# One-head aggregation of a graph layer: rows gathered by blocks of 256 edges into a ring of 37 blocks, weighted rows in a ring of their own

## The chip, the cores and the metric

The kernel runs on one core of a Trainium2 chip. The metric is the device time of one execution in microseconds (us), smaller is better. Before the change it is 3248.41 us, the median of three runs (3247.21 to 3250.48).

## What is computed

Two layers of a graph network work on 3125 nodes with 256 features and 50,000 edges that are sorted by destination. Each layer joins a graph attention, a linear attention and a mixture of experts. Layer 1 runs two graph convolutions, the first with 4 heads of 128 features, the second with one head of 256. The change is in the second. Cut to it, the reference is:

```python
h = (x @ W2).reshape(N, 1, 256)
e = leaky_relu(a_src[src] + a_dst[dst], 0.2)
e = exp(e - segment_max(e, dst)[dst])
alpha = e / segment_sum(e, dst)[dst]
msg = h[src] * alpha[:, :, None]
out = segment_sum(msg, dst)
```

The hard part on the chip is `h[src]`, a gather of 50,000 rows, and the sum by destination, which is done as a matmul with one-hot matrices.

## The kernel before

The edges are padded to 196 blocks of 256 (`NB`, `EB`, `SUB` = 2 halves of 128). The nodes are 25 tiles of 128 (`NT`). As the edges are sorted, a merged walk over blocks and tiles has 196 + 24 = 220 windows (`W`): a window is one block together with one tile of destinations, and a block that reaches over a border between tiles stands in two windows or more. `K.window` holds the tile of each window, so the block of window w is w less its tile. `K.src_col` holds the sources by windows: a block in two windows is gathered twice, and edges outside the window's tile have a one-hot row of zeros.

Stages follow one another with a barrier between them (its records have line 121). The one-head pass has three: the scores (`edge_scores_l1`, "score_h1", 2309 to 2480 us), the softmax over destinations (`segment_softmax`, "soft_h1", to 2507) and the aggregation (`aggregate`, "sum_h1", to 2907). The trace drops digits of such names: score_h, soft_h, sum_h.

A gathered row is 257 float32 numbers. A gather is one indirect DMA that POOL issues for 128 rows. Of the 220 windows 66 are staged (`STAGED`, w % 10 in 2, 5, 8): their rows are gathered ahead during the scores (58 windows, `EARLY`) and the softmax (8) by `gather_rows` (L1092), and stored in DRAM (`K.kept2`) by `store_rows` (L1102). In the aggregation SP loads them back (L1520) into 3 places, and POOL gathers the other 154 windows, 308 gathers (L1532), into 7 places.

For each window the engines of the aggregation do this:

- ACT makes the one-hot matrices three windows ahead (`one_hot`, L1539 twice and L1544), waits for the rows and puts three further columns behind them (L1554).
- DVE waits for the rows and multiplies them by the attention weight in place (`message`, L1587, 128x514 float32).
- PE multiplies one-hot by rows (L1573): 2 matmul calls of 128x259 float32, which the profile shows as 4 records.
- DVE adds the result to the tile of the accumulator (`add`, L1596). Which tile is known only at run time: a register is loaded from `K.window` for it (L1592). This has records of DVE's sequencer, marked DVEq: a register operation for the address, TENSOR_LOAD, register operations, SEQ_ASSERT.

A gather place comes free when the matmul of its window is done (`s_sum`). DVE runs a loop of 10 turns with 20 windows each (L1604) and an unrolled last turn; the message of window w + 2 stands ahead of the addition of window w. The other engines' code is unrolled.

```python
def message(i, j):
    w = i * J + j
    sem, at, per_turn = landed[j]
    dve.wait_ge(sem, i * per_turn + at)
    ...
def add(i, j):
    w = i * J + j
    window = dve.value_load(K.window[0:1, bass.ds(w, 1)], min_val=0, max_val=NT - 1)
    dve.wait_ge(s_sum, w + 1)
    dve.wait_ge(s_acc, w + 1)
```

The change also touches the linear attention of layer 0 (`linear_attention_l0`, "mix0", 102 to 264 us). There POOL issues 104 other gathers (L756), SP stores what they bring (L742, L744), and PE, ACT and DVE compute keys and values.

## Time and profile before

| | us |
|---|---|
| median of the runs | 3248.41 |
| the profiled execution | 3251.05 |
| its span in the profile | 3249.5 |
| mix0 stage | 102 to 264 |
| score_h1 stage | 2309 to 2480 |
| soft_h1 stage | 2480 to 2507 |
| sum_h1 stage | 2507 to 2907 |

| engine | busy us in the whole span | share |
|---|---|---|
| PE | 2236.9 | 69% |
| DVE | 2059.2 | 63% |
| POOL | 1710.4 | 53% |
| ACT | 1245.7 | 38% |

The shares are means over some twenty stages with different limits. The mean granted clock of TensorE was 0.801 of full speed over the span. In the rows further down, idle time ahead of an operation stands in brackets with what ended it; "issue" means that the profile shows nothing that the engine waited for.

### The profile page before, as it was taken

How to read it: one execution, taken by the hardware profiler on the slowest of the kernel's cores; microseconds unless marked ns; L12 is line 12 of the kernel's file. 1: busy time of each engine (PE TensorE's matmuls, PEld its weight loads, DVE VectorE, ACT ScalarE, POOL GpSimd, SP SyncE). 2: the span in 40 equal slices, each digit the busy share in tenths (PEclk: the TensorE clock that was granted, in tenths of full speed). 3: DMA queues.
4: the chain of work that ended last, by engine and by line, in shares of the span. 5: the costliest groups of instructions: out<-in, count | busy, mean ns of one | idle time of the engine just before them, and what ended most of it. 6: DMA issues, size and time to landing. Idle time of an engine off the chain costs nothing. (4 is left out here: it accounts for less than half of the span.)

```text
span 3249.5 us, 49670 instructions
## 1 busy us (share of the span) xinstructions
PE 2236.9 (69%) x10992; PEld 1507.9 (46%) x10993; DVE 2059.2 (63%) x3849; ACT 1245.7 (38%) x3616; POOL 1710.4 (53%) x1802
## 2 busy tenths in 40 slices
PE   3635878767997389948674799997662677654693
PEld 2322333334555356535563677776451444433341
DVE  7487777787888343452676788887592566665221
ACT  3223333326775211234001566775201667652010
POOL 1586777733554301132454877774466777751213
PEclk9866787778999599979766899998755998985555
DMA  4768898874885278835996788886896555530444
GB/s 140 205 182 230 262 262 261 261 229 142 218 218 156 103 257 285 260 93 193 364 394 201 239 272 275 282 279 166 243 305 177 148 146 149 149 104 23 131 152 131
DMA packets 456712, 673.21 MB, mean 207 GB/s; under 512 B 67155, under 2 KB 333837, under 8 KB 456002
## 3 DMA queue, kind: packets, MB, share of 16 engines
q1 hardware_dynamic: 334017, 357.96, 35.9%
q0 software_dynamic: 87248, 263.43, 27.3%
q10 hardware_dynamic: 35296, 50.06, 4.3%
q8 instruction: 64, 1.05, 0.1%
q14 instruction: 87, 0.70, 0.1%
HBM read 494.85 MB, written 177.80 MB: 207 GB/s over the span
## 5 line engine op out<-in xcount | busy, mean ns | idle before, releaser
L1532 POOL DMA_INDIRECT xn<-table,src_col x572 | 590.8, 1033 | 180.9 <-issue 154.1
L1573 PE MATMUL sum_h_ps<-xn,sum_h_hot 128*128 128x261 f32 (+1 forms) x1936 | 527.6, 416 | 186.3 <-DVE xn L1587 142.3
L1573 PEld LDWEIGHTS sum_h_ps<-xn,sum_h_hot 128*128 128x128 f32 x1936 | 371.8, 202 | 334.8 <-DVE xn L1587 242.5
L1092 POOL DMA_INDIRECT arena_a<-table,src_col x264 | 265.3, 1005 | 276.4 <-issue 187.0
L978 POOL DMA_INDIRECT arena_b<-table,src_col x336 | 318.5, 948 | 111.7 <-issue 110.8
L1587 DVE TENSOR_TENSOR xn<-xn,al 128x514 f32<-128x514 f32 (+1 forms) x352 | 243.9, 693 | 163.4 <-DMA xn<-table,src_col 159.6
L1596 DVE TENSOR_TENSOR arena_a<-arena_a,sum_h_ps 128x522 f32 (+1 forms) x440 | 246.3, 560 | 60.8 <-issue 41.1
L1706 PE MATMUL sum_ps<-xn,sum_hot 128*128 128x264 f32 x880 | 246.1, 407 | 31.6 <-DVE arena_a L1729 12.6
L1689 POOL TENSOR_TENSOR xn<-xn,al 128x264 f32<-128x264 f32 x220 | 155.2, 707 | 173.0 <-DMA xn<-edge_h 170.6
L999 PE MATMUL score_ps_hd<-arena_a,score_hot 128*128 x1320 | 244.8, 337 | 0.0
L1009 ACT ACTIVATE xn<-score_ps_en 128x512 f32<-128x512 f32 x220 | 131.4, 597 | 291.1 <-PE score_ps_en L995 288.9
L1706 PEld LDWEIGHTS sum_ps<-xn,sum_hot 128*128 128x128 f32 x880 | 152.2, 191 | 125.3 <-issue 86.9
L995 PE MATMUL score_ps_en<-enc_rows,score_attr 30*128 30x256 bf16 x440 | 103.4, 323 | 122.3 <-DVE xn L1037 77.2
L999 PEld LDWEIGHTS score_ps_hd<-arena_a,score_hot 128*128 128x128 bf16 x1320 | 131.1, 113 | 95.5 <-issue 63.1
L1040 DVE TENSOR_REDUCE al<-xn 128x528 f32 (+1 forms) x220 | 154.7, 703 | 32.8 <-DVE xn L1037 31.9
L756 POOL DMA_INDIRECT xn<-table,src_col x104 | 124.2, 1194 | 85.7 <-issue 84.9
L1558 ACT ACTIVATE xn<-xn,al 128x129 f32<-128x129 f32 x528 | 167.3, 388 | 0.0
L1573 PE MATMUL sum_h_ps<-arena_b,sum_h_hot 128*128 128x261 f32 x704 | 166.3, 383 | 0.5 <-issue 0.5
L1037 DVE TENSOR_TENSOR xn<-xn,score_ps_hd 128x528 f32<-128x528 f32 x220 | 153.4, 697 | 16.2 <-PE score_ps_hd L999 14.2
L1554 ACT ACTIVATE xn<-al 128x4 f32<-128x4 f32 (+1 forms) x352 | 71.3, 203 | 234.9 <-DMA xn<-table,src_col 234.1
L1539 ACT ACTIVATE sum_h_away<-iota_row,rel_col 128x128 f32<-128x128 f32 x440 | 149.1, 386 | 11.5 <-DVE sum_h_one L1599 11.5
L2051 POOL DMA_DIRECT2D y_slots<-al x32 | 28.4, 888 | 223.2 <-DVE al L2027 223.1
(516 smaller groups left out, 4631.2 us busy)
## 6 DMA issues: line engine op xcount, KB each, us to landing
xn<-edge_h SPq DMA_DIRECT2D x220, 264.0 KB, 3.2
edge_h<-arena_b SPq DMA_DIRECT2D x84, 528.0 KB
arena_b<-kept SPq DMA_DIRECT2D x66, 516.0 KB, 5.5
xn_t<-edge_rows SPq DMA_DIRECT2D x110, 256.0 KB, 4.6
score_h_hot<-hots SPq DMA_DIRECT2D x220, 128.0 KB
kept<-arena_a ACTq DMA_DIRECT2D x40, 516.0 KB, 8.6
xn<-kept SPq DMA_DIRECT2D x66, 257.0 KB
arena_a<-in_f_w SPq DMA_DIRECT2D x16, 1024.0 KB, 8.6
```

The source lines that it names most:

```text
L978: pool.indirect_dma_start(rows[:, q, k, :], None, K.table0[:, :], bass.IndirectOffsetOnAxis(ap=K.src_col[:, g * GS + k:g * GS + k + 1], ax ...
L999: ins = pe.matmul(ps_hd[:, m, s, 0:D + H], lhsT=hot[:, q, edges[s]], rhs=near[:, window, c, :], start=(c == 0), stop=(c == 2))
L1037: dve.tensor_tensor(prod[:, m, :].rearrange("p (s d) -> p s d", s=SUB), enc[:, m, :].rearrange("p (s d) -> p s d", s=SUB), ps_hd[:, m, :, ...
L1040: dve.tensor_reduce(al[:, bass.ds(w * SUB, SUB), :], prod[:, m, :].rearrange("p (s h r) -> p s h r", s=SUB, h=H), AX, ALU.add).then_inc(s_ ...
L1092: pool.indirect_dma_start(rows[:, q, s, :], None, table, bass.IndirectOffsetOnAxis(ap=K.src_col[:, w * SUB + s:w * SUB + s + 1], axis=0)). ...
L1532: pool.indirect_dma_start(rows[w][:, s, 0:RW], None, table, bass.IndirectOffsetOnAxis(ap=K.src_col[:, w * SUB + s:w * SUB + s + 1], axis=0 ...
L1558: ins = act.activation(cols, cols, ACT.Copy, scale=al[:, w * SUB + 1, h:h + 1])
L1573: ins = pe.matmul(ps[:, u, b, 0:part], lhsT=hot[:, w % QH, s, :], rhs=rows[w][:, s, b * part:(b + 1) * part], start=(s == 0), stop=(s == S ...
L1587: dve.tensor_tensor(view, view, al[:, bass.ds(w * SUB, HALF), :].rearrange("p s h -> p (s h)").unsqueeze(2).broadcast_to([P, HALF * H, RW ...
L1596: dve.tensor_tensor(out, out, ps[:, j % U2, :, 0:part], ALU.add).then_inc(s_acc, 1)
L1689: pool.tensor_tensor(view, view, al[:, bass.ds(w * SUB + 1, 1), :].rearrange("p s h -> p (s h)").unsqueeze(2).broadcast_to([P, H, R]), ALU ...
L1706: ins = pe.matmul(ps[:, u, 0:ROW0], lhsT=hot[:, q, s, :], rhs=rows[:, q, s, :], start=(s == 0), stop=(s == SUB - 1))
```

## The change

The one-head pass gathers each block once, whatever the number of its windows. `K.src_block` holds the sources by blocks; it is made in mix0 from `K.src_s` by one DMA, a conversion on DVE, four transposes on PE and a copy. Two further rows of `K.window` are made there by DVE: for each window the place of its block in a ring of 37 (`AT_SLOT`, the block modulo 37) and the number of blocks that must have landed (`AT_COUNT`, the block plus 1).

The units that are gathered ahead are 59 blocks in place of 66 windows: 52 in the scores stage and 7 in the softmax. The aggregation of the one-head pass is a function of its own, `aggregate_blocks`. POOL gathers 137 blocks, 274 gathers, into the ring. From block 37 on it waits until the block that was there before is used (`s_ready`, counted by DVE's messages); it also waits for the gather eight blocks ago. SP loads the staged blocks, six blocks ahead, waits for every block in order and counts them in `s_block`. DVE loads place and count of a window into registers, waits for `s_block` to reach the count, and writes the weighted rows to a ring of their own (`message_rows`, 5 places). ACT writes its three columns there and waits for a place, not for the rows. PE reads from `message_rows`. The four-head pass keeps the old function.

So that the ring of 37 blocks has room, `arena_a`, `xn` and `xn_t` become parts of one tile `K.wide`; their sizes stay.

```diff
-EARLY = {H1: 56, 1: 58}
+EARLY = {H1: 56, 1: 52}
+STAGED_BLOCKS = [b for b in range(NB) if b % 10 in (2, 5, 8)]
+RING = 37
+AT_SLOT, AT_COUNT = 32, 64
...
+        HB = NB // 2
+        block_i = flat[0:HB, 0:2 * EB].rearrange("p (c e) -> p c e", c=2)
+        block_f = flat[0:HB, 2 * EB:4 * EB].rearrange("p (c e) -> p c e", c=2)
+        ahead = flat[:, 4 * EB:4 * EB + W]
+        index = flat[:, 5 * EB:5 * EB + W]
+        laps = flat[:, 6 * EB:6 * EB + W]
...
+            sp.dma_start(block_i.bitcast(I32), K.src_s.rearrange("(c p) e -> p c e", c=2)).then_inc(s_block, 16)
...
+            pool.iota(index, [[1, W]], base=0, channel_multiplier=0, allow_small_or_imprecise_dtypes=True).then_inc(s_index, 1)
...
+            pe.wait_ge(s_cast, 1)
+            for c in range(2):
+                for k in range(SUB):
+                    ins = pe.transpose(ps_m[:, 0, (c * SUB + k) * HB:(c * SUB + k + 1) * HB], block_f[:, c, k * P:(k + 1) * P], K.ident[0:HB, 0:HB])
+            ins.then_inc(s_cols, 1)
...
+            dve.wait_ge(s_block, 16)
+            dve.tensor_copy(block_f, block_i.bitcast(I32)).then_inc(s_cast, 1)
+            dve.wait_ge(s_index, 1)
+            far = slice(0, P)
+            step(dve.tensor_copy(ahead[far], K.window[far, :]))
+            step(dve.tensor_tensor(index[far], index[far], ahead[far], ALU.subtract))
+            dve.tensor_scalar(K.window[AT_COUNT:AT_COUNT + 32, :], index[AT_COUNT:AT_COUNT + 32], 1.0, None, ALU.add)
+            step(dve.tensor_scalar(laps[far], index[far], float(RING), None, ALU.is_ge))
+            for lap in range(2, (NB - 1) // RING + 1):
+                step(dve.scalar_tensor_tensor(laps[far], index[far], float(lap * RING), laps[far], ALU.is_ge, ALU.add))
+            step(dve.scalar_tensor_tensor(K.window[AT_SLOT:AT_SLOT + 32, :], laps[AT_SLOT:AT_SLOT + 32], -float(RING), index[AT_SLOT:AT_SLOT + 32], ALU.mult, ALU.add))
+            dve.wait_ge(s_cols, 1)
+            step(dve.tensor_copy(K.src_block[:, :].rearrange("e (c p k) -> e c p k", c=2, k=SUB),
+                                 ps_m[:, 0, 0:NB * SUB].rearrange("e (c k p) -> e c p k", c=2, k=SUB)))
...
-def gather_rows(pool, K, table, rows, windows, s_free):
+def gather_rows(pool, K, column, table, rows, units, s_free):
 
     Q = rows.shape[1]
-    for n, w in enumerate(windows):
+    for n, unit in enumerate(units):
         q = n % Q
         if n >= Q:
             pool.wait_ge(s_free[q], 16 * (n // Q))
         for s in range(SUB):
             pool.indirect_dma_start(rows[:, q, s, :], None, table,
-                                    bass.IndirectOffsetOnAxis(ap=K.src_col[:, w * SUB + s:w * SUB + s + 1], axis=0)).then_inc(K.gath[q], 16)
+                                    bass.IndirectOffsetOnAxis(ap=column[:, unit * SUB + s:unit * SUB + s + 1], axis=0)).then_inc(K.gath[q], 16)
...
-            gather_rows(pool, K, table, held, STAGED[first:early], s_free)
+            gather_rows(pool, K, K.src_block if H == 1 else K.src_col, table, held, staged[first:early], s_free)
...
+def aggregate_blocks(prog, K, table, kept, acc, extra):
+    RW, X = D + 1, extra.shape[2]
+    QM, QH, U2, QS, LEAD, AHEAD, J = 5, 5, 4, 4, 6, 3, J1
+    with Stage(prog, "sum_h1") as st:
+        al = K.al[:, 0:WS].rearrange("p (s h) -> p s h", h=1)
+        home = NT * acc.shape[2]
+        home += home % 2
+        ring = K.wide[:, home:home + RING * SUB * RW].rearrange("p (q s r) -> p q s r", q=RING, s=SUB)
+        at = WSP * 3
+        message_rows = K.al[:, at:at + QM * SUB * (RW + X)].rearrange("p (q s r) -> p q s r", q=QM, s=SUB)
+        hot = st.sbuf("hot", [P, QH, SUB, P])
+        away = st.sbuf("away", [P, 2, SUB, P])
+        one = st.sbuf("one", [P, 1])
+        ps = st.psum("ps", [P, U2, 512])
+        s_gath, gathered = K.gath, list(K.gathered)
+        QG = len(s_gath)
+        s_rows = [st.sem(f"rows{q}") for q in range(QS)]
+        s_block, s_ready, s_act, s_sum, s_acc, s_one, s_away = (st.sem(n) for n in ("block", "ready", "act", "sum", "acc", "one", "away"))
+        direct = [b for b in range(NB) if b not in STAGED_BLOCKS]
+        landed = {}
+        for n, b in enumerate(direct):
+            landed[b] = (s_gath[n % QG], gathered[n % QG] + 16 * SUB * (n // QG + 1))
+        for n, b in enumerate(STAGED_BLOCKS):
+            landed[b] = (s_rows[n % QS], 16 * (n // QS + 1))
+        def free_after(b):
+            return b - RING + NT
+        block = st.block()
+        @block.sync
+        def _(sp):
+            n = 0
+            for b in range(NB):
+                while n < len(STAGED_BLOCKS) and STAGED_BLOCKS[n] <= b + LEAD:
+                    at = STAGED_BLOCKS[n]
+                    if at >= RING:
+                        sp.wait_ge(s_ready, free_after(at))
+                    sp.dma_start(ring[:, at % RING, :, :], kept[n * EB:(n + 1) * EB, :].rearrange("(s p) r -> p s r", p=P)).then_inc(s_rows[n % QS], 16)
+                    n += 1
+                sp.wait_ge(*landed[b])
+                sp.sem_inc(s_block, 1)
+        @block.gpsimd
+        def _(pool):
+            st.clear_stale(pool)
+            for n, b in enumerate(direct):
+                if b >= RING:
+                    pool.wait_ge(s_ready, free_after(b))
+                if n >= QG:
+                    pool.wait_ge(s_gath[n % QG], gathered[n % QG] + 16 * SUB * (n // QG))
+                for k in range(SUB):
+                    pool.indirect_dma_start(ring[:, b % RING, k, :], None, table,
+                                            bass.IndirectOffsetOnAxis(ap=K.src_block[:, b * SUB + k:b * SUB + k + 1], axis=0)).then_inc(s_gath[n % QG], 16)
+        @block.scalar
+        def _(act):
+            def one_hot(w):
+                for k in range(SUB):
+                    ins = act.activation(away[:, w % 2, k, :], K.iota_row[:, :], ACT.Abs, bias=K.rel_col[:, w * SUB + k:w * SUB + k + 1], scale=-1.0)
+                ins.then_inc(s_away, 1)
+                if w >= QH:
+                    act.wait_ge(s_sum, w - QH + 1)
+                act.wait_ge(s_away, w + 1)
+                act.activation(hot[:, w % QH, :, :], away[:, w % 2, :, :], ACT.Relu, bias=one[:, 0:1], scale=-1.0).then_inc(s_act, 1)
+            act.wait_ge(s_one, 1)
+            for w in range(AHEAD):
+                one_hot(w)
+            for w in range(W):
+                if w + AHEAD < W:
+                    one_hot(w + AHEAD)
+                if w >= QM:
+                    act.wait_ge(s_sum, w - QM + 1)
+                act.activation(message_rows[:, w % QM, :, RW:RW + X], extra[:, w * SUB:(w + 1) * SUB, :], ACT.Copy).then_inc(s_act, 1)
+        @block.tensor
+        def _(pe):
+            for w in range(W):
+                pe.wait_ge(s_ready, w + 1)
+                pe.wait_ge(s_act, min(2 * W, 2 * (w + 1) + AHEAD))
+                if w >= U2:
+                    pe.wait_ge(s_acc, w - U2 + 2)
+                for k in range(SUB):
+                    ins = pe.matmul(ps[:, w % U2, 0:RW + X], lhsT=hot[:, w % QH, k, :], rhs=message_rows[:, w % QM, k, :],
+                                    start=(k == 0), stop=(k == SUB - 1))
+                ins.then_inc(s_sum, 1)
+        @block.vector
+        def _(dve):
+            def message(i, j):
+                w = i * J + j
+                slot = dve.value_load(K.window[AT_SLOT:AT_SLOT + 1, bass.ds(w, 1)], min_val=0, max_val=RING - 1)
+                count = dve.value_load(K.window[AT_COUNT:AT_COUNT + 1, bass.ds(w, 1)], min_val=1, max_val=NB)
+                dve.wait_ge(s_block, count)
+                dve.tensor_tensor(message_rows[:, j % QM, :, 0:RW], ring[:, slot, :, :],
+                                  al[:, bass.ds(w * SUB, SUB), :].broadcast_to([P, SUB, RW]), ALU.mult).then_inc(s_ready, 1)
+            def add(i, j):
+                w = i * J + j
+                window = dve.value_load(K.window[0:1, bass.ds(w, 1)], min_val=0, max_val=NT - 1)
+                dve.wait_ge(s_sum, w + 1)
+                dve.wait_ge(s_acc, w + 1)
+                dve.tensor_tensor(acc[:, window, :], acc[:, window, :], ps[:, j % U2, 0:RW + X], ALU.add).then_inc(s_acc, 1)
+            dve.memset(one[:, :], 1.0).then_inc(s_one, 1)
+            dve.memset(acc, 0.0).then_inc(s_acc, 1)
+            message(0, 0)
+            message(0, 1)
+            turns = W // J
+            with aligned(dve, 0, turns - 1) as i:
+                for j in range(J):
+                    message(i + (j + 2) // J, (j + 2) % J)
+                    add(i, j)
+            for j in range(J):
+                if j + 2 < J:
+                    message(turns - 1, j + 2)
+                add(turns - 1, j)
+            dve.wait_ge(s_acc, W + 1)
+        for q in range(QG):
+            K.gathered[q] += 16 * SUB * len(range(q, len(direct), QG))
...
-        aggregate(prog, K, f"sum_h{H}", H, RW, table, kept, acc, keep)
+        if H == H1:
+            aggregate(prog, K, f"sum_h{H}", H, RW, table, kept, acc, keep)
+        else:
+            aggregate_blocks(prog, K, table, kept, acc, keep)
...
-        K.xn = prog.sbuf("xn", [P, NT, D])
-        K.xn_t = prog.sbuf("xn_t", [P, 2, NPAD])
+        K.wide = prog.sbuf("wide", [P, NT * 526 + NT * D + 2 * NPAD])
+        K.arena_a = K.wide[:, 0:NT * 526]
+        K.xn = K.wide[:, NT * 526:NT * (526 + D)].rearrange("p (t d) -> p t d", t=NT)
+        K.xn_t = K.wide[:, NT * (526 + D):].rearrange("p (k n) -> p k n", k=2)
...
+        K.src_block = prog.sbuf("src_block", [P, NB * SUB], I32)
...
```

## Rows read from the trace of the kernel before

**Rows 1.** Windows view, aggregation: length, each engine's busy us (operations), clock, DMA, GB/s.
```profile
2507.00:2907.20 400.20, 273.78 (x880) 173.43 (x880) 244.04 (x442) 273.17 (x880) 300.04 (x308) 0.90 0.53 145
```

**Rows 2.** View of waits, 2514 to 2905 us: total us, times, longest.
```profile
DVE xn L1587 <- DMA xn<-table,src_col: 109.3, 110, 2.9
...
POOL xn L1532 <- issue: 81.3, 267, 0.3
```

**Rows 3.** Timeline of POOL (start, us, operation, [idle before]): ends of three stages.
```profile
2472.57 0.95 POOL L1092 DMA_INDIRECT arena_a<-table,src_col  x1 [0.31 <-issue]
...
2480.49 0.94 POOL L1092 DMA_INDIRECT arena_a<-table,src_col  x1 [6.98 <-issue]
...
2500.26 0.94 POOL L1092 DMA_INDIRECT arena_a<-table,src_col  x1 [0.30 <-issue]
...
2507.93 0.94 POOL L1532 DMA_INDIRECT xn<-table,src_col  x1 [6.72 <-POOLq L121]
...
2900.53 0.94 POOL L1532 DMA_INDIRECT xn<-table,src_col  x1 [0.30 <-issue]
```

**Rows 4.** POOL's aggregation gathers by line: ns min/median/max, first and last; landing.
```profile
L1532 POOL DMA_INDIRECT xn<-table,src_col x308: 940/946/2472, 2507.9 to 2900.5; - x154
...
DMA to landing us min/median/max: 2.8/3.2/4.2
```

**Rows 5.** Timelines of DVE and ACT: last operations of scores and softmax.
```profile
2447.54 0.42 DVE L1291 TENSOR_TENSOR x<-x,score_h_ps_t 128x256 f32<-128x256 f32 x1 [0.44 <-PE score_h_ps_t L1220]
...
2495.26 0.58 ACT L1429 ACTIVATE al<-last_col 128x440 f32<-128x440 f32 x1
```

**Rows 6.** Timeline of DVE with its rows landed: three additions.
```profile
2528.40 0.42 DVE L1596 TENSOR_TENSOR arena_a<-arena_a,sum_h_ps 128x259 f32 x1 [0.23 <-issue]
...
2529.48 0.43 DVE L1596 TENSOR_TENSOR arena_a<-arena_a,sum_h_ps 128x259 f32 x1
...
2530.64 0.42 DVE L1596 TENSOR_TENSOR arena_a<-arena_a,sum_h_ps 128x259 f32 x1
```

**Rows 7.** By line, DVE's sequencer, 2527.3 to 2528.5: one register load.
```profile
L1592 DVEq FUSED_REGOPS  x2: 53/122/190, 2527.5 to 2527.9; - x2
...
L1592 DVEq TENSOR_LOAD <-window x1: 305/305/305, 2527.6 to 2527.6; - x1
...
L1592 DVEq SEQ_ASSERT  x1: 23/23/23, 2528.2 to 2528.2; - x1
...
L1594 DVEq EVENT_SEMAPHORE  x1: 21/21/21, 2528.2 to 2528.2; - x1
```

**Rows 8.** Timeline of DVE, unrolled turn: additions alone; the loads' assertions by line.
```profile
2905.89 0.42 DVE L1596 TENSOR_TENSOR arena_a<-arena_a,sum_h_ps 128x259 f32 x1 [0.41 <-PE sum_h_ps L1573]
...
2906.72 0.42 DVE L1596 TENSOR_TENSOR arena_a<-arena_a,sum_h_ps 128x259 f32 x1 [0.40 <-PE sum_h_ps L1573]
...
L1592 DVEq SEQ_ASSERT  x2: 23/23/23, 2905.6 to 2906.5; - x2
```

**Rows 9.** Timeline of ACT, not held: one window to the next.
```profile
2523.81 0.51 ACT L1544 ACTIVATE sum_h_hot<-sum_h_away,sum_h_one 128x256 f32<-128x256 f32 x1
...
2525.09 0.51 ACT L1544 ACTIVATE sum_h_hot<-sum_h_away,sum_h_one 128x256 f32<-128x256 f32 x1
```

**Rows 10.** Windows view, PE full at its low clock, two windows.
```profile
2599.67:2602.50 2.83, 2.83 (x8) 2.08 (x7) 2.33 (x5) 2.06 (x8) 2.22 (x3) 0.53 0.40 115
```

**Rows 11.** By line, turns of DVE's loop in both passes.
```profile
L1604 DVEq COMPARE_BRANCH  x22: 41/56/69, 1806.7 to 2874.2; - x22
```

**Rows 12.** Timeline of DVE, first three messages of the aggregation.
```profile
2513.95 2.06 DVE L1587 TENSOR_TENSOR xn<-xn,al 128x514 f32<-128x514 f32 x3
```

**Rows 13.** Stage mix0: gathers by line; timelines of DVE's and SP's last.
```profile
L756 POOL DMA_INDIRECT xn<-table,src_col x104: 942/946/3492, 103.0 to 258.0; - x104
...
259.63 0.98 DVE L890 SCALAR_TENSOR_TENSOR enc_rows<-mix_enc_parts,mix_part_is,enc_rows 30x256 bf16<-30x256 bf16 x2
...
261.45 0.61 SPq L744 DMA_DIRECT2D arena_a<-xn  x1
```

More of the change, by code:

```diff
@@ L711, in linear_attention_l0 @@
         rest = st.sbuf("rest", [P, NT, H0])
+        HB = NB // 2
[4 more added lines that the diff above has]
+        laps = flat[:, 6 * EB:6 * EB + W]
+        s_block, s_index, s_cast, s_cols = (st.sem(n) for n in ("block", "index", "cast", "cols"))
         s_encw, s_round, s_rest, s_lower, s_low = (st.sem(n) for n in ("encw", "round", "rest", "lower", "low"))
@@ L1149, in edge_scores_l1 @@
         first, early = FIRST[H], EARLY[H]
+        staged = STAGED_BLOCKS if H == 1 else STAGED
         L = WSP // C * P
@@ L1326, in segment_softmax @@
         s_free = [st.sem(f"free{q}") for q in range(KQ)]
-        early, late = (EARLY[H], len(STAGED) - EARLY[H]) if table is not None else (0, 0)
+        staged = STAGED_BLOCKS if H == 1 else STAGED
+        early, late = (EARLY[H], len(staged) - EARLY[H]) if table is not None else (0, 0)
         if late:
@@ L1356, in _ @@
             if late:
-                gather_rows(pool, K, table, held, STAGED[early:], s_free)
+                gather_rows(pool, K, K.src_block if H == 1 else K.src_col, table, held, staged[early:], s_free)
         @block.tensor
@@ L2261, in _ @@
             st.clear_stale(pool)
-            gather_rows(pool, K, K.table1, held, STAGED[0:FIRST[H1]], s_free)
+            gather_rows(pool, K, K.src_col, K.table1, held, STAGED[0:FIRST[H1]], s_free)
         def context(pe, t):
@@ L2897, in build @@
         K.edge_h0 = prog.dram("edge_h0", [W * EB, ROW0])
-        K.arena_a = prog.sbuf("arena_a", [P, NT * 526])
         K.arena_b = prog.sbuf("arena_b", [P, NT * H0 * (DH0 + 1)])
@@ L2912, in build @@
         K.kept1 = prog.dram("kept1", [len(STAGED) * EB, H1 * (DH1 + 1)])
-        K.kept2 = prog.dram("kept2", [len(STAGED) * EB, D + 1])
+        K.kept2 = prog.dram("kept2", [len(STAGED_BLOCKS) * EB, D + 1])
         width = H1 * (DH1 + 1) + H1 + 1
```

## The prediction

> **What bounds the kernel now.** The change acts on the one-head aggregation of layer 1, so I read first the view by windows for that stage (2507 to 2907 us): of 400 us POOL is busy 300.0, PE 273.8, ACT 273.2 and DVE 244.0 [rows 1]. No engine is full, so the busy share doesn't name the bound; the view of waits does. DVE waits 109.3 us for gathered rows to land, and POOL waits for nobody: its idle time is 267 pauses of 0.3 us ahead of a gather ("issue") [rows 2]. POOL issues 308 gathers, 940 to 946 ns each [rows 4], with a pause of 0.30 us: from the first at 2507.93 to the last at 2900.53 that is 392.6 us over 307 steps, 1.28 us each [rows 3]. So the issue of gathers paces this stage: 220 windows, 70% of them gathered here, 2 gathers each.
>
> The same engine ends the two stages before. In the scores stage DVE, which works behind PE there, is through at 2448, POOL issues until 2473.5, and the next stage's first gather comes at 2480.49 [rows 3, 5]. In the softmax ACT's last operation ends at 2495.84 and POOL's last gather at 2501.2 [rows 3, 5].
>
> The second thing to read is how near the next engine is. Where DVE has its rows it runs from one addition to the next in 1.08 and 1.16 us [rows 6]. ACT's cycle, unheld, is 1.28 us (2523.81 to 2525.09) [rows 9]. PE at its low clock (0.53 granted, so about the 1.2 GHz level) took 2.83 us for 8 matmul records, two windows: 1.42 us a window [rows 10]. The stage runs at 400/220 = 1.82.
>
> **What DVE's cycle is made of.** Its engine needs 0.69 + 0.42 = 1.11 us for a message and an addition, but the records of its sequencer show as much work. One load of a register from SBUF (L1592) is four records: register operations 53 ns, the load 305, register operations 190, the assertion 23, in all 571 ns; they begin at 2527.5 and the semaphore step behind them comes at 2528.2 [rows 7]. So one load holds the sequencer for some 0.72 us, pauses between the records in it. With an address that is known ahead (the last turn, unrolled) the first record is missing: I take 0.64. There DVE's additions come 0.83 us apart although one takes 0.42 [rows 8]. The rows name PE, whose matmuls had ended last, but the load's assertion comes at 2905.6 and 2906.5, 0.2 to 0.3 us ahead of each addition, and the next load can't start before the addition is issued: I read the 0.83 as the load with its steps, which holds back the engine's next operation.
>
> A rule of the Trainium skill speaks against the change: DMA: Bandwidth & Descriptors, section Latency and other measured facts, gives tensor_load a floor of some 600 ns. This trace has 571 ns of records and some 0.72 us in all [rows 7]. By the page's figure two more loads would be 1.2 us a window; an estimate from it is a cycle of 1.08 + 1.2 + 0.07 = 2.35 us and a total near 3352.
>
> **The change, part by part.**
>
> Gathers. By blocks there are 196 x 2 = 392 gathers, by windows 440: 48 fewer. The scores stage gathers 52 units for 58: 12 gathers x 1.25 (0.95 and the pause of 0.30) = 15.0 us less, all of it on the path, since the others end at 2448 and POOL would end at 2458.5. The softmax gathers 7 units for 8: 2 x 1.25 = 2.5; POOL would still end at 2498.7, behind ACT's 2495.84. Both go off the time: -17.5 us. In the aggregation 274 gathers for 308 would be -34 x 1.28 = -43.5 us if POOL still paced it. The two waits ahead of a block (ring place, gather eight blocks ago) are met long before: 16 gathers are 20 us, a landing takes 3.2 [rows 4]; and the pause is 0.30 with or without a wait, so they cost nothing while the ring has room.
>
> DVE. Each message now loads the ring place and the count of blocks into registers before it is issued. That is two loads more on the sequencer of DVE, in all 220 windows. I see nothing in the trace that would hide them: a load stands in program order ahead of the message that uses it, behind it stand the addition (with a load of its own), and PE and ACT wait for both. The cycle of the loop becomes 1.08 + 2 x 0.72 = 2.52, and I add 0.07 for the wait on a register's value and the ring's address, which replace a wait on a constant: the semaphore step ahead of the addition is such a step, 21 ns and its pauses [rows 7]. So 2.59 us, against 1.82 now and 1.11 of the engine's own work. At this cycle PE (1.42 at the low clock) and ACT (1.28) stay hidden, and POOL, at 1.75 us a block, runs ahead until the ring holds it.
>
> The stage: from its start at 2507.2 to the first message 6.8 us (the accumulator's memset, under which the first messages' loads lie), then two messages: 8.1 [rows 12]. 200 windows in the loop x 2.59 = 518. Ten turns of the loop: branch, counter and restart, 40 to 69 ns records with pauses [rows 11], 0.3 each, now in the open: 3. The last turn, unrolled: 18 x (0.83 + 2 x 0.64 + 0.07) = 39.2, and two additions without a message, 1.7. Sum 570.0 us. Before, the last addition ended at 2907.14 [rows 8], so 399.9 us. The stage grows by 170.1.
>
> Bounds of the new cycle, which no row shows. Below: the address step saved in both loads and no further step, 1.08 + 2 x 0.64 = 2.36; the stage is then 523, the total 3354. Above: the slower of the two cycles, 1.16, and 0.15 for the steps of ring address and register wait, 2.75; stage 605, total 3436. I take 2.59: the two loads are the same instruction as the one in [rows 7], on the same engine and the same tile.
>
> SP now passes on each landing to one semaphore, one block after the other: a hop more, under 0.2 us by the steps of a sequencer [rows 7], in the path of a block but not of the rate, and DVE is late anyway. The messages go to a ring of their own with the same shapes: 0. ACT no longer waits for rows: 0. 59 loads of staged blocks for 66: 0, they are hidden.
>
> Early stage (attention of layer 0), where indices and places are made. POOL issues 104 gathers there from 103.0 to 258.0 and ends it (SP stores until 262.1, DVE's last step ends at 260.6) [rows 13]. A new iota stands ahead of the gathers: some 0.3. One more DMA stands first in SP's queue, and PE's first matmuls stand behind the conversion of the indices and four transposes: up to 2 us on PE and the DVE chain behind it, of which 1.5 lie under POOL's end. I take +0.5 (0 to 3). The transposes and about eleven small operations of DVE fall in its first wait of that stage.
>
> **Sum.** 3251.05 (profiled execution; span 3249.5) + 0.5 - 17.5 + 170.1 = 3404.1. The median of the runs is 2.6 below the profiled one: 3401.5, so 3402.
>
> **The rivals.** (a) The loads hide. If the sequencer can run them under its engine's work, or an adjacent pair costs little, POOL goes on pacing: 3251.05 + 0.5 - 17.5 - 43.5 - 2.6 = 3188, faster. The point at which this decides is a DVE cycle of under 1.6 us (350/220), that is both loads together under 0.5. For it: DVE now idles 0.7 us a window, and in the loop as it is the load is hidden. Against: idle time of 0.7 doesn't hold 1.44, and the additions in the last turn stand 0.83 apart. 9%. (b) The pair overlaps, so that it costs one load: cycle 1.87, stage 414.5, +14.6: 3246, no difference. Against: load and assertion of one are in order [rows 7]. 4%. (c) It is worse than forecast: a turn of the loop grows by some 160 records (40 loads of four), and if each of ten turns had to wait for instructions as long as a DMA lands (3.2), the 32 us would give 3434, with the long cycle above 3450. The page shows no such wait now. 6%. (d) Between (b) and the forecast's lower bound, the register operations of the two loads are run together: with a cycle of 2.1 us the stage is 65 longer, 3297. 3%. That the change doesn't do what it says would be seen in 308 gathers; I give it nothing of its own.
>
> **How the numbers follow.** The forecast's own range, 3354 to 3436, has 78%. With a few us on each side for the early stage and for (c), 3345 to 3440 should hold 8 in 10. What can be told from no change is about 0.2%, 6.5 us. Faster: (a) and a part of (b), 10%. Same: most of (b), 3%. Slower: 87%.
>
> **What would show it.** Right: 660 loads of registers on DVE in this stage for 220; additions in the loop 2.5 to 2.7 us apart; DVE's waits "issue" and not gathered rows; POOL with waits for DVE's messages, its last gather far ahead of the stage's end; PE and ACT waiting for DVE; the stage some 570 us; the gathers in the scores stage ended 15 us earlier. Wrong: additions under 1.9 us apart, DVE still waiting for landings; or a pause at each turn of the loop; or the early stage longer by over 3 us.

## The result, and the profile after

The kernel with the change takes 3517.67 us (median of 8 runs, 3513.27 to 3525.16), the kernel before 3249.84 beside it: a ratio of 1.0826 (95% interval 1.0812 to 1.0839). That is slower, as forecast, but by 268 us for 153, and above the forecast's range of 3345 to 3440. The profiled execution took 3512.11 us with a span of 3510.6.

The page after: busy sums, granted clock, and two groups of the stage (line, engine, operation | busy us, mean ns | idle ahead and what ended it).

```profile
PE 2410.0 (69%) x10996; PEld 1585.5 (45%) x10997; DVE 2070.3 (59%) x3860; ACT 1235.6 (35%) x3616; POOL 1664.3 (47%) x1755
...
PEclk9757787779995999787779999966555555555555
...
L1738 PE MATMUL sum_h_ps<-al,sum_h_hot 128*128 128x259 f32 x880 | 459.0, 677 | 233.2 <-DVE al L1749 233.2
...
L1718 ACT ACTIVATE sum_h_hot<-sum_h_away,sum_h_one 128x256 f32<-128x256 f32 x220 | 111.6, 507 | 408.4 <-PE sum_h_ps L1738 408.2
```

The same stage by windows, and its waits (total us, times, longest):

```profile
2487.00:3169.70 682.70, 459.04 (x880) 258.21 (x880) 251.88 (x442) 261.25 (x880) 262.72 (x274) 0.50 0.28 76
```

```profile
DVE al L1749 <- issue: 317.6, 210, 2.1
POOL wide L1706 <- DVE al L1749: 257.9, 111, 11.1
PE sum_h_ps L1738 <- DVE al L1749: 232.6, 217, 17.5
DVE wide L1757 <- issue: 97.8, 216, 0.7
...
DVE al L1749 <- SPq L1695: 10.9, 7, 1.9
DVE wide L1757 <- PE sum_h_ps L1738: 0.5, 1, 0.5
```

The stage lasts 682.7 us, for 400.2 in [rows 1], with the same DVE operations (251.9 us busy for 244.0). POOL and PE wait for DVE now, ACT for PE behind it, and DVE hardly for anybody: 318 us ahead of messages and 98 ahead of additions are "issue". Its 109 us of waiting for rows [rows 2] have shrunk to 11 (SP's count). The granted clock was 0.50 over the stage (the 1.2 GHz level), with 217 waits of PE for DVE in 220 windows. PE's 459 us stay hidden all the same: DVE waited 0.5 us in all for PE.

Timeline of DVE in the loop, and by line the register loads of one window (ns min/median/max):

```profile
2601.52 0.42 DVE L1757 TENSOR_TENSOR wide<-wide,sum_h_ps 128x259 f32 x1 [0.45 <-issue]
2603.60 0.69 DVE L1749 TENSOR_TENSOR al<-wide,al 128x514 f32 x1 [1.66 <-issue]
2604.75 0.42 DVE L1757 TENSOR_TENSOR wide<-wide,sum_h_ps 128x259 f32 x1 [0.46 <-issue]
2606.68 0.69 DVE L1749 TENSOR_TENSOR al<-wide,al 128x514 f32 x1 [1.50 <-issue]
```

```profile
L1754 DVEq TENSOR_LOAD <-window x1: 530/530/530, 2603.7 to 2603.7; - x1
...
L1746 DVEq TENSOR_LOAD <-window x1: 315/315/315, 2604.9 to 2604.9; - x1
...
L1747 DVEq TENSOR_LOAD <-window x1: 521/521/521, 2605.6 to 2605.6; - x1
```

Of each window's 3.1 us the engine works 1.11 and stands 2. Three loads follow one another: the tile's from 2603.7, the ring place's from 2604.9, the count's from 2605.6. The middle one takes 315 ns, near the 305 of [rows 7]; the other two take 521 and 530. By line from 2500 to 3130 us (the last two rows, over the whole stage, are the branches and steps of the loop):

```profile
L1746 DVEq TENSOR_LOAD <-window x203: 305/313/328, 2501.7 to 3129.7; - x102
...
L1747 DVEq TENSOR_LOAD <-window x202: 517/521/533, 2502.5 to 3127.6; - x101
...
L1754 DVEq TENSOR_LOAD <-window x203: 517/524/536, 2500.6 to 3128.6; - x102
...
L1764 DVEq COMPARE_BRANCH  x11: 41/56/80, 2494.6 to 3118.5; - x11
L1764 DVEq FUSED_REGOPS  x10: 85/85/99, 2495.1 to 3056.5; - x10
```

From the first loop step at 2495.1 to the tenth at 3056.5 are 9 turns of 20 windows: 561.4/180 = 3.12 us a window. I call this the cycle below and read it the same way in each run.

### The profile page after: what moved, and what is told of

It reads as the page before. It is cut to its first block and busy times, and to the rows that moved or that the text cites. A ratio compares the mean times of both kernels' runs of the same rounds, so it can differ in the third digit from the quotient of the medians.

```text
span 3510.6 us, 51737 instructions
## 1 busy us (share of the span) xinstructions
PE 2410.0 (69%) x10996; PEld 1585.5 (45%) x10997; DVE 2070.3 (59%) x3860; ACT 1235.6 (35%) x3616; POOL 1664.3 (47%) x1755
## 5 line engine op out<-in xcount | busy, mean ns | idle before, releaser
L1738 PE MATMUL sum_h_ps<-al,sum_h_hot 128*128 128x259 f32 x880 | 459.0, 677 | 233.2 <-DVE al L1749 233.2
L1738 PEld LDWEIGHTS sum_h_ps<-al,sum_h_hot 128*128 128x128 f32 x880 | 258.2, 324 | 433.7 <-DVE al L1749 391.9
L1706 POOL DMA_INDIRECT wide<-table,src_block x274 | 262.7, 959 | 314.5 <-DVE al L1749 257.9
L1565 POOL DMA_INDIRECT wide<-table,src_col x264 | 290.7, 1101 | 80.7 <-issue 72.7
L1606 PE MATMUL sum_h_ps<-wide,sum_h_hot 128*128 128x261 f32 x1056 | 250.9, 388 | 50.4 <-ACT wide L1591 30.3
L1866 PE MATMUL sum_ps<-wide,sum_hot 128*128 128x264 f32 x880 | 246.6, 406 | 31.1 <-DVE wide L1889 11.4
L1030 PE MATMUL score_ps_hd<-wide,score_hot 128*128 x1320 | 241.8, 333 | 0.0
L1606 PEld LDWEIGHTS sum_h_ps<-wide,sum_h_hot 128*128 128x128 f32 x1056 | 197.8, 191 | 96.1 <-issue 36.1
L1849 POOL TENSOR_TENSOR wide<-wide,al 128x264 f32<-128x264 f32 x220 | 156.3, 711 | 170.4 <-DMA wide<-edge_h 167.2
L1123 POOL DMA_INDIRECT wide<-table,src_col x132 | 139.6, 1058 | 194.9 <-issue 129.3
L1591 ACT ACTIVATE wide<-wide,al 128x129 f32<-128x129 f32 x528 | 167.2, 388 | 0.0
```

The source lines that it names most:

```text
L1030: ins = pe.matmul(ps_hd[:, m, s, 0:D + H], lhsT=hot[:, q, edges[s]], rhs=near[:, window, c, :], start=(c == 0), stop=(c == 2))
L1565: pool.indirect_dma_start(rows[w][:, s, 0:RW], None, table, bass.IndirectOffsetOnAxis(ap=K.src_col[:, w * SUB + s:w * SUB + s + 1], axis=0 ...
L1591: ins = act.activation(cols, cols, ACT.Copy, scale=al[:, w * SUB + 1, h:h + 1])
L1606: ins = pe.matmul(ps[:, u, b, 0:part], lhsT=hot[:, w % QH, s, :], rhs=rows[w][:, s, b * part:(b + 1) * part], start=(s == 0), stop=(s == S ...
L1706: pool.indirect_dma_start(ring[:, b % RING, k, :], None, table, bass.IndirectOffsetOnAxis(ap=K.src_block[:, b * SUB + k:b * SUB + k + 1], ...
L1738: ins = pe.matmul(ps[:, w % U2, 0:RW + X], lhsT=hot[:, w % QH, k, :], rhs=message_rows[:, w % QM, k, :], start=(k == 0), stop=(k == SUB - 1))
```

## The experiments

**The loads' price.** Theory T1: a load that reads the other half of the partitions (0 to 63 or 64 to 127) than the load before it takes 0.52 us for 0.30. The ring place stands on partition 32, the count on 64, the tile on 0, so two of three cross. T2: a load is slow when the load before it was not on partition 0. T3: a load is slow when it follows soon on another, wherever it reads.

The first four runs are one execution each. The differences of time read from them, from 104 us up, are far above the 12 us between the shortest and the longest of the changed kernel's eight.

The first leaves out the count's load. DVE waits for as many blocks as the window's number plus 1, which is up to 24 more than it needs; SP adds the missing 24 once all blocks have landed.

```diff
-                count = dve.value_load(K.window[AT_COUNT:AT_COUNT + 1, bass.ds(w, 1)], min_val=1, max_val=NB)
-                dve.wait_ge(s_block, count)
+                dve.wait_ge(s_block, w + 1)
...
+            sp.sem_inc(s_block, W - NB)
```

> The changed kernel without the load of the count: SP raises its counter by 24 more at the end, and the message of window w waits for w + 1 blocks, a number known without a load. Theory (DVE's sequencer carries the loads one after the other): the loop's cycle of 3.11 us loses one load with its steps, some 0.86 us, and becomes 2.25; about 3320 us. What makes two of the three loads take 525 ns in place of 305 is open. (T1) A load is slow when it goes over from partitions 0 to 63 to partitions 64 to 127 or back: then the loads left, on partitions 0 and 32, are both near 305 ns, the cycle is 2.03 and the time about 3275. (T2) A load is slow when the one before it was not on partition 0: then the tile's load stays at 525, and the time is about 3320. Rival (TensorE at its low clock, busy 2.09 us a window, or the landings through SP bound it): the time stays at 3512.

Measured: 3267.75 us. By line, the two loads left and the loop's steps:

```profile
L1747 DVEq TENSOR_LOAD <-window x220: 299/302/349, 2485.4 to 2922.9; - x110
...
L1754 DVEq TENSOR_LOAD <-window x220: 296/304/325, 2494.7 to 2925.3; - x110
...
L1764 DVEq FUSED_REGOPS  x10: 85/85/99, 2493.5 to 2855.2; - x10
```

With nothing on partition 64 both loads are short, the tile's too, which nothing was done to. T2 falls: the tile's load follows one on partition 32 and takes 304 ns. The cycle is 361.7/180 = 2.01. One load gone took away 1.11 us: 0.44 for the two crossings, which leaves 0.67 for itself with its steps. That is an estimate, as DVE waits 26.5 us for blocks here in the 340 us from 2510 to 2850.

The second keeps all three loads and puts place and count on partition 0, beside the tile.

```diff
-                slot = dve.value_load(K.window[AT_SLOT:AT_SLOT + 1, bass.ds(w, 1)], min_val=0, max_val=RING - 1)
-                count = dve.value_load(K.window[AT_COUNT:AT_COUNT + 1, bass.ds(w, 1)], min_val=1, max_val=NB)
+                slot = dve.value_load(K.where[0:1, bass.ds(w, 1)], min_val=0, max_val=RING - 1)
+                count = dve.value_load(K.where[0:1, bass.ds(w + W, 1)], min_val=1, max_val=NB)
```

> The changed kernel with ring places and counts in a tile of their own on partition 0, so that all three loads of a window read partition 0. T1 and T2: every load is near 305 ns, the cycle falls by 0.44 to about 2.67 us and the time to about 3415. Rival (T3: what slows a load is how soon it follows another, wherever it reads): two of three stay at 525 ns and the time at 3512.

Measured: 3413.09 us.

```profile
L1746 DVEq TENSOR_LOAD <-where x220: 299/305/317, 2495.3 to 3068.7; - x110
...
L1747 DVEq TENSOR_LOAD <-where x220: 298/302/327, 2496.0 to 3069.3; - x110
...
L1754 DVEq TENSOR_LOAD <-window x220: 297/306/322, 2505.3 to 3071.7; - x110
...
L1764 DVEq FUSED_REGOPS  x10: 85/85/99, 2503.4 to 2977.6; - x10
```

T3 falls: all three loads are short, though they follow one another as before. The cycle is 474.2/180 = 2.63, where the prediction had 2.59, and the time 3413 for its 3402. How much of that is luck is told further down. The granted clock was still 0.56 here (2487 to 3073 us), and the cycle fell by 0.49: TensorE at its low clock didn't set it.

The third moves the words to partitions 64 and 96 (`AT_SLOT, AT_COUNT = 64, 96`); now the ring place must be the slow one, and the count the fast one.

> The changed kernel with the ring places on partition 64 and the counts on partition 96 (they are on 32 and 64 in the changed kernel). Both theories give the same time, 3512, and differ in which load is fast. T1 (going over between the halves 0 to 63 and 64 to 127): ring place 525, count 305, tile 525 ns. T2 (the load after one that was not on partition 0): ring place 305, count 525, tile 525 ns.

Measured: 3520.91 us.

```profile
L1746 DVEq TENSOR_LOAD <-window x217: 309/524/544, 2499.1 to 3168.0; - x109
...
L1747 DVEq TENSOR_LOAD <-window x217: 304/308/322, 2499.9 to 3168.8; - x109
...
L1754 DVEq TENSOR_LOAD <-window x215: 516/523/536, 2508.9 to 3169.6; - x108
```

T1 holds: 0 to 64 slow, 64 to 96 fast, 96 to 0 slow. The exceptions in the first row fit it too: the two loads of 309 and 310 ns (2504.1 and 2507.2) belong to messages that stand right behind another message, with no addition and no load of a tile between, so they go from 96 to 64. What in the chip makes the crossing dear is not shown by these runs.

**The loads alone.** The kernel before with two unused loads of the tile ahead of each one-head message, nothing else of the change:

```diff
+                if by_act:
+                    for _ in range(2):
+                        dve.value_load(K.window[0:1, bass.ds(w, 1)], min_val=0, max_val=NT - 1)
                 sem, at, per_turn = landed[j]
```

> The kernel before, with its gathers, ring and waits, plus two loads from partition 0 ahead of each message of the one-head aggregation; their values aren't used. Theory: the cycle is 1.08 + 2 x 0.72 = 2.52 us, the stage some 555 us for 400, the time about 3405. If loads hid under the engine's work or the waits for rows, 3251. If each further load took 525 ns, the cycle would be 2.96 and the time 3500.

Measured: 3378.70 us, 129 above the kernel before on that chip. The added loads, from 2520 to 2780, and the loop's steps:

```profile
L1586 DVEq TENSOR_LOAD <-window x214: 297/304/315, 2520.4 to 2778.2; - x107
```

```profile
L1607 DVEq FUSED_REGOPS  x10: 85/85/99, 2510.1 to 2947.2; - x10
```

The cycle is 437.1/180 = 2.43. The loads slow the kernel without blocks, ring or SP's counting. The forecast for it was 26 us too high: there a load costs (2.43 - 1.08)/2 = 0.67, not 0.72.

**One word for three.** Place, tile and what is left of the count are packed into one word, unpacked by register shifts (the tile of the first two windows of a turn is still loaded for the addition). One load a window, as before the change:

```diff
-                slot = dve.value_load(K.window[AT_SLOT:AT_SLOT + 1, bass.ds(w, 1)], min_val=0, max_val=RING - 1)
-                count = dve.value_load(K.window[AT_COUNT:AT_COUNT + 1, bass.ds(w, 1)], min_val=1, max_val=NB)
-                dve.wait_ge(s_block, count)
+                word = dve.value_load(K.where[0:1, bass.ds(w, 1)], min_val=0, max_val=1024 * RING - 1)
...
+                dve.wait_ge(s_block, w + 1 + left)
```

> The changed kernel with one load in place of three: ring place, tile and the number of blocks are packed in one word on partition 0, which the message loads and takes apart with shifts and masks; the addition uses the tile from the register (in 2 windows of 20, at the turn of the loop, it loads it as before). Theory (the loads were the whole loss): DVE's cycle is 1.08 us plus some 0.3 for taking the word apart, 1.4, below what the gathers allow (274 x 1.28 = 350 us, 1.59 a window), so POOL paces the stage again and the time is 3190 to 3200, faster than before by about 1.7%. If taking apart costs over 0.6 us, DVE paces it still: cycle 1.8, time about 3245. If something else of the change (the hop through SP, the ring, TensorE's clock) costs as well, the time lies above 3250.

Measured: 3233.16 us, ratio 0.9947 (0.9930 to 0.9963). It beats both kernels, the one before by 0.5%, yet is 33 to 43 us above the 3190 to 3200 expected. Two things stand behind that: POOL's gathers had grown, and DVE's cycle where nothing holds it is 1.62 us for the 1.4 expected. The same kernel was measured a second time, on the chip of the run that follows:

> e5_packed once more, on the chip of e7_packed_scalar, for the comparison of the two: 3233 us, within 4 us, and 0.995 of the kernel before.

It gave 3234.91, ratio 0.9958 (0.9942 to 0.9973). Its gathers and the loop's steps by line, timelines of POOL and DVE over the same stretch, and the group of its messages from 2520 to 2800:

```profile
L1708 POOL DMA_INDIRECT wide<-table,src_block x274: 942/980/2451, 2486.9 to 2877.1; - x137
...
L1770 DVEq FUSED_REGOPS  x10: 85/85/99, 2494.3 to 2821.0; - x10
```

```profile
2699.99 1.32 POOL L1708 DMA_INDIRECT wide<-table,src_block  x1 [0.30 <-issue]
2701.61 1.32 POOL L1708 DMA_INDIRECT wide<-table,src_block  x1 [0.31 <-issue]
...
2706.48 0.95 POOL L1708 DMA_INDIRECT wide<-table,src_block  x1 [0.30 <-issue]
```

```profile
2699.79 0.70 DVE L1755 TENSOR_TENSOR al<-wide,al 128x514 f32 x1 [0.59 <-issue]
...
2701.41 0.69 DVE L1755 TENSOR_TENSOR al<-wide,al 128x514 f32 x1 [0.59 <-issue]
...
2706.68 0.69 DVE L1755 TENSOR_TENSOR al<-wide,al 128x514 f32 x1 [0.99 <-SPq L1697]
```

```profile
L1755 DVE TENSOR_TENSOR al<-wide,al 128x514 f32 x154 | 107.1, 695 | 114.5 <-issue 60.7 <-SPq L1697 53.8
```

The gather at 2699.99 starts 0.20 us after the start of a message (2699.79) and takes 1.32 us; the next does the same. The one at 2706.48 starts 0.20 before its message and takes 0.95. A stretched gather ends some 0.8 us after the message does (2701.31 and 2700.49). The timelines of the whole stage from 2490 us on bear this out: 132 of the 133 gathers over 1.0 us start 0.05 to 0.51 us after the start of a message and end 0.80 to 0.84 after its end, and the 32 that start under an addition are all short. And 1.32 + 0.30 = 1.62 is also DVE's cycle here where nothing holds it, so the two can stay in step for gathers on end. From the first gather to the last are 390.2 us over 273 steps, 1.43 each for 1.25. DVE's own waits are shared between its sequencer (60.7 us of "issue") and rows (53.8): each engine holds the other at times.

The Trainium skill bears on this: SBUF — State Buffer, section Who interferes with whom, states that a DVE instruction with two inputs in SBUF contends with a GpSimd instruction that reads SBUF. The trace agrees for a multiplication of two SBUF tensors against an indirect DMA (0.95 us becomes 1.32), and the gathers that start under an addition, which has one input in PSUM, stay at 0.95.

Two runs test it. In the first each message is two operations with one tensor input each, and the weight as the scalar of a partition:

```diff
-                dve.tensor_tensor(message_rows[:, j % QM, :, 0:RW], ring[:, slot, :, :],
-                                  al[:, bass.ds(w * SUB, SUB), :].broadcast_to([P, SUB, RW]), ALU.mult).then_inc(s_ready, 1)
+                for k in range(SUB):
+                    ins = dve.tensor_scalar(message_rows[:, j % QM, k, 0:RW], ring[:, slot, k, :],
+                                            al[:, bass.ds(w * SUB + k, 1), 0], None, ALU.mult)
+                ins.then_inc(s_ready, 1)
```

> e5_packed with each message (one tensor_tensor that reads two tensors from SBUF, 0.67 us) written as two tensor_scalar operations with one tensor input each and the weight as the scalar of its partition. Theory S: POOL's gathers in e5_packed last 1132 ns in the mean for 946 because a gather that starts while DVE reads two tensors from SBUF stands until DVE is done, so the two share something. Then most of the 274 gathers are back at 946 ns (mean under 1000), POOL's cycle is 1.25 us a gather again, and the time is 3185 to 3205. Rival M: it is the traffic into memory (DVE writes the same bytes beside the landings) or the queue that is full; then the mean stays over 1080 ns and the time within 6 us of e5_packed, at 3230 to 3240. Rival U: shorter operations hold POOL for a shorter time only: a mean between 1000 and 1080 ns and 3205 to 3230.

Measured: 3250.70 us, ratio 1.0006 (0.9991 to 1.0021).

```profile
L1708 POOL DMA_INDIRECT wide<-table,src_block x274 | 263.6, 962 | 94.2 <-issue 75.8
```

```profile
2600.26 0.62 DVE L1756 TENSOR_SCALAR al<-wide,al 128x257 f32 x2 [0.83 <-issue]
```

```profile
L1772 DVEq FUSED_REGOPS  x10: 85/85/99, 2501.7 to 2842.1; - x10
```

Most gathers are short again (mean 962 ns for 1124), as theory S had it, but its time missed by 46 us: DVE's cycle went from 1.82 (326.7/180) to 340.4/180 = 1.89. In the timeline DVE is idle 0.83 us ahead of a message for 0.59, with "issue"; that the second operation's register steps fill the difference is argued and not shown. So the edit took the stretch from the gathers and gave DVE a longer cycle.

The second keeps one operation and its steps, and moves the weights to PSUM once:

```diff
+            dve.tensor_copy(ps_al[:, 0:WS], al[:, :, 0]).then_inc(s_al, 1)
...
-                                  al[:, bass.ds(w * SUB, SUB), :].broadcast_to([P, SUB, RW]), ALU.mult).then_inc(s_ready, 1)
+                                  ps_al[:, bass.ds(w * SUB, SUB)].rearrange("p (s h) -> p s h", h=1).broadcast_to([P, SUB, RW]), ALU.mult).then_inc(s_ready, 1)
```

> e5_packed with the 440 weights of each partition copied to a bank of PSUM once (about 0.5 us, at the start of the stage), from where the messages read them: DVE then reads one tensor from SBUF and one from PSUM, in one operation with the same steps of its sequencer, which e7_packed_scalar couldn't keep. Theory S (a message with two SBUF inputs holds back a gather that starts under it): mean of the 274 gathers under 980 ns, the commonest distance of DVE's additions 1.62 us as before, the stage 20 to 28 us shorter than 411, and 3203 to 3218 us. Rival M (the bytes that DVE writes, or anything else of the message, hold the gather): mean over 1080 ns and 3230 to 3240. Rival D (DVE's sequencer with its 1.62 us a window sets the pace in any case, as it does at 1.80 in e7_packed_scalar): gathers short, and the time over 3225.

Measured: 3213.87 us, ratio 0.9893 (0.9876 to 0.9909), inside the 3203 to 3218 that theory S expected, and the fastest kernel of this study. By line, with the group of its messages from 2500 to 2800:

```profile
L1710 POOL DMA_INDIRECT wide<-table,src_block x274: 942/949/958, 2488.5 to 2830.5; - x137
```

```profile
L1757 DVE TENSOR_TENSOR al<-wide,sum_h_ps_al 128x514 f32 x175 | 120.9, 691 | 114.9 <-issue 76.1 <-SPq L1699 38.8
```

```profile
L1774 DVEq FUSED_REGOPS  x10: 85/85/99, 2495.9 to 2805.9; - x10
```

No gather is over 958 ns, though 107 of them start under a message, and they come 342.0/273 = 1.25 us apart. The message writes the same bytes and takes as long (691 ns for 695 in the mean), so it is the place of its second input that held POOL. The cycle is 310.0/180 = 1.72. POOL's last gather ends at 2831.5 and the stage's last addition at 2868.3, 37 us later: DVE is now late. So of the 33 to 43 us that the packed kernel lacked, the stretch makes up some 20 (3234.91 less 3213.87). The rest would be DVE's cycle, by these waits (76.1 us of "issue", 38.8 for rows); no run separates it.

Last, the same edit in the kernel before, with nothing of the change:

> The kernel before with nothing changed but the weights of the one-head messages in PSUM, as in e9_weights_psum. It tells what the weights' place alone is worth and what is left for the gathers by blocks. In the kernel before 36 of the 308 gathers last over 1000 ns, 8.7 us above 946 in sum. Theory S: none does any more, POOL still paces, and the time is 3238 to 3245 (ratio 0.9965 to 0.9985); of the 1.07% by which e9_weights_psum beats the kernel before, some 0.8% is then the blocks with one packed word. Rival: DVE's and POOL's meeting moves elsewhere or DVE's wait for rows eats it: within 2 us of the kernel before.

Measured: 3235.46 us, ratio 0.9962 (0.9951 to 0.9974), a little more than expected.

```profile
L1535 POOL DMA_INDIRECT xn<-table,src_col x308: 942/946/955, 2496.1 to 2879.8; - x154
```

First to last gather are 383.7 us for 392.6 in [rows 3]: 8.9 less, which lies in the interval of 8 to 16 us. So of the 1.07% that the PSUM version gains, 0.38% is the weights' place, taken alone, and some 0.7% the gathers by blocks, once they don't cost loads. The split depends on the order: in the packed kernel the same move of the weights was worth 0.65% (0.9893 against 0.9958).

## Why the prediction was right in direction and wrong in size

- **The failed step: the two loads.** "I take 2.59" for the cycle; it was 3.12. The reason given, the same instruction on the same engine and tile as in [rows 7], left out the partition, which no row varied. Two of the three loads in a window cross between the halves of the partitions, at 0.52 us for 0.30: 2 x 0.22 = 0.44 of the missing 0.53, and one of them is the tile's load, which the change doesn't touch. With all words on one partition the cycle is 2.63, which is 0.04 above the sum; the last 0.05 stands in no record of a load and stays open. The upper bound of 2.75 was built from the steps seen and didn't cover a dearer load.
- **Luck in the rest of the sum.** That 2.63 comes so near to 2.59 is in part luck, for two terms miss in opposite ways. Two loads in the kernel before cost (2.43 - 1.08)/2 = 0.67 each, for 0.72. By this estimate 2.63 - 1.08 - 2 x 0.67 = 0.21 is left for the ring's address, the wait on a register and a share of the loop's turns, for 0.07 and 0.015.
- **The stage.** 682.7 us for 570.0. Head: to the end of the second message at 2495.16, 8.2 us for 8.1. Loop: 623.3 (to the branch at 3118.5) for 521. Rest: 51.2 for 40.9; there the additions come 2.66 us apart for 2.18, again with two crossings of 0.22:

```profile
3140.34 0.43 DVE L1757 TENSOR_TENSOR wide<-wide,sum_h_ps 128x259 f32 x1 [0.35 <-issue]
...
3143.00 0.43 DVE L1757 TENSOR_TENSOR wide<-wide,sum_h_ps 128x259 f32 x1 [0.36 <-issue]
```

- **The mechanism** held: loads stand in the open on DVE's sequencer, POOL fills the ring and waits 258 us for messages, PE and ACT wait behind DVE. Rivals (a), (b) and (d), in which loads hide, fall with it.
- **A misread row.** The prediction took the 0.83 us between the last additions [rows 8] for the load with its steps, and held it against rival (a). The packed kernel has no load there, and its last additions (second run) are 0.79 us apart:

```profile
2883.78 0.42 DVE L1763 TENSOR_TENSOR wide<-wide,sum_h_ps 128x259 f32 x1 [0.37 <-DVE wide L1763]
2884.57 0.42 DVE L1763 TENSOR_TENSOR wide<-wide,sum_h_ps 128x259 f32 x1 [0.36 <-PE sum_h_ps L1740]
```

  So 0.79 us stay without a load. The addition also waits for the one before it (`s_acc`), and [rows 8] can't tell that wait from the load: that this argument pointed the right way was luck. The sequencer's records in [rows 7] carried the forecast, and that loads stand in the open is shown by the run with two unused ones.
- **Rival (c)**, a wait for instructions at each turn, got its sign right and its cause wrong: the time is above 3450, but the branches take 41 to 80 ns for 41 to 69 [rows 11], and no two additions of the loop are more than 3.61 us apart, for 3.07 in the median. A pause of 3.2 us at a turn would show as more than 6. What lifts the time is the loads.
- **POOL's part** came as forecast. Timeline of POOL, first and last gather of the aggregation:

```profile
2487.74 0.94 POOL L1706 DMA_INDIRECT wide<-table,src_block  x1 [6.87 <-POOLq L124]
...
3057.11 0.95 POOL L1706 DMA_INDIRECT wide<-table,src_block  x1 [0.30 <-issue]
```

  The aggregation's first gather comes 20.2 us earlier than in [rows 3], for 17.0. Of this the scores' first gather was already 4.0 earlier (2305.3 for 2309.3), although mix0 had ended later, which the change doesn't explain; the rest, 16.2, goes with the 14 gathers fewer, for 17.5. POOL's last gather ends 112 us ahead of the stage.
- **Stage mix0**: +0.5 forecast with 0 to 3 as bounds, +2.2 measured. DVE's last operation and SP's last DMA:

```profile
261.78 0.98 DVE L921 SCALAR_TENSOR_TENSOR enc_rows<-mix_enc_parts,mix_part_is,enc_rows 30x256 bf16<-30x256 bf16 x2
```

```profile
263.62 0.60 SPq L755 DMA_DIRECT2D wide<-wide  x1
```

- **PE at its low clock**: 1.42 us a window was forecast from 8 records, 459.0/220 = 2.09 is what the stage has at 0.50. The step was hidden, so it cost nothing. Whether it would bound a cycle near 2 us at that clock no run shows: at 2.01 us, without the count, the granted clock was 0.86 and PE took 1.39 us a window (248.93 us busy over 179.5 windows, 2500 to 2860).
- **The gathers in rival (a)**: 3188 was forecast if POOL went on pacing. The packed kernel comes nearest to that case, at 3233: its POOL issues until 7 us before the stage ends, but a DVE that is not held by loads stretches its gathers. With the weights in PSUM it is 3214, where DVE's cycle of 1.72 ends 37 us after POOL. So the 3188 also needed a mean DVE cycle under 1.6 us, and the shortest of a kernel with the ring was 1.72.

## What to carry to other kernels

On DVE here, a value loaded into a register was work of the engine's sequencer, in order and in the open once the engine had less to do per window than the sequencer: count such loads per iteration before an edit adds one, and pack small integers into one word. Put the words that DVE loads in turn on partitions of the same half. Where POOL issues indirect DMAs and DVE works beside it, look whether DVE's operations read two tensors from SBUF; one of them in PSUM freed POOL here at the cost of one copy.

## What the runs showed of the hardware that was not expected

- A register load from SBUF on DVE takes 0.30 us, and 0.52 when the load before it read the other half of the partitions: pairs 32 to 64, 64 to 0, 0 to 64 and 96 to 0 were slow, 0 to 32, 64 to 96, 32 to 0 and loads that stay on 0 fast. Other engines were not tried.
- With its steps a further load on DVE costs 0.62 us (2.63 less 2.01, one partition against no count) to 0.67 us (in the kernel before).
- An indirect DMA's issue on POOL, 0.95 us, becomes 1.32 when it starts 0.2 us after the start of a DVE message with two SBUF inputs (it ends some 0.82 us after the message's end), and stays at 0.95 beside one with its second input in PSUM.
